# A three-block transformer stack on one core: new transfer times and a new priority table in the planner that orders the instructions

**Profile.** How to read it: one execution, slowest core, us unless ns; L and a number is a source line. 1 busy time by engine, 2 the same in 40 slices (tenths; PEclk the granted TensorE clock), 3 DMA queues, 4 the chain that set the end, 5 groups by cost and what they waited for, 6 DMA issues and landing times. The chain is left out here.

```text
span 2300.6 us, 51723 instructions
## 1 busy us (share of the span) xinstructions
PE 1884.8 (82%) x21385; PEld 1280.5 (56%) x21385; DVE 1554.9 (68%) x3419; ACT 801.2 (35%) x1298; POOL 594.2 (26%) x561
## 2 busy tenths in 40 slices
PE   3899999999999998788888888787767877778785
PEld 2566666666666656354455456676644544445454
DVE  5745555554545546566666667888888888887874
ACT  0333333333333332243344343433333434344342
POOL 1322222222222202011111111224433434333334
PEclk7999999999999999899999998877778878787786
DMA  4000000000000001222222224333212211122110
GB/s 150 1 1 1 1 1 1 1 1 1 1 2 1 1 1 29 70 49 55 55 66 64 48 62 91 88 98 91 65 45 53 42 42 42 44 63 45 41 32 10
DMA packets 167464, 89.54 MB, mean 39 GB/s; under 512 B 9393, under 2 KB 165810, under 8 KB 166978
## 3 DMA queue, kind: packets, MB, share of 16 engines
q1 hardware_dynamic: 167010, 85.70, 15.7%
q0 software_dynamic: 224, 0.54, 0.1%
HBM read 46.36 MB, written 39.85 MB: 37 GB/s over the span
## 5 line engine op out<-in xcount | busy, mean ns | idle before, releaser
L1252 PE MATMUL slots<-band_r 64*64 64x64 bf16 (+4 forms) x5120 | 420.9, 280 | 108.6 <-DVE nmx L1135 61.6
L1007 ACT ACTIVATE probs<-slots 128x1024 f32<-128x1024 f32 (+1 forms) x416 | 357.4, 891 | 413.0 <-PE slots L1252 409.4
L1135 DVE TENSOR_REDUCE nmx<-slots 128x8 f32<-128x1024 f32 (+2 forms) x352 | 407.6, 1214 | 102.6 <-PE slots L1252 102.3
L1252 PEld LDWEIGHTS slots<-band_r 64*128 64x128 bf16 (+2 forms) x5120 | 201.0, 129 | 311.0 <-issue 138.3
L1178 DVE SCALAR_TENSOR_TENSOR rope_part<-slots,bias_qk,rope_band 128x256 f32<-128x256 f32 x512 | 212.5, 478 | 195.3 <-PE slots L1252 171.1
L1252 PE MATMUL slots<-mask,ident_bf 128*128 128x256 bf16 (+1 forms) x896 | 230.0, 340 | 75.7 <-DMA band_r<-scratch 50.2
L1252 PE MATMUL ctx_ps<-probs,band_va 64*32 64x64 f32 (+4 forms) x5120 | 253.7, 326 | 16.0 <-ACT ctxT L927 10.7
L906 POOL TENSOR_TENSOR band_r<-rope_part 128x512 f32<-128x512 f32 x128 | 164.8, 1287 | 275.4 <-DVE rope_part L1178 275.4
L864 POOL TENSOR_TENSOR rstd<-var_eps,minus_half 128x2 f32<-128x2 f32 x128 | 88.7, 697 | 544.8 <-DVE var_eps L1048 541.5
L1252 PE MATMUL slots<-nmT,pick 64*128 64x256 bf16 (+2 forms) x2560 | 219.6, 244 | 0.1
L1252 PE MATMUL slots<-xT,band_qk 128*128 128x256 f32 x1536 | 201.1, 288 | 7.6 <-DVEq L1184 5.4
(11 more groups left out here) (171 smaller groups left out, 2871.4 us busy)
## 6 DMA issues: line engine op xcount, KB each, us to landing
band_r<-scratch SPq DMA_DIRECT2D x192, 192.0 KB
scratch<-parts SPq DMA_DIRECT2D x96, 192.0 KB, 2.2
scratch<-parts SPq DMA_DIRECT2D x96, 128.0 KB, 2.1
scratch<-parts SPq DMA_DIRECT2D x96, 64.0 KB, 1.8
x<-in_x SPq DMA_DIRECT2D x16, 128.0 KB, 2.6
out<-x SPq DMA_DIRECT2D x16, 128.0 KB, 1.8
band_r<-in_band_qk_a SPq DMA_DIRECT2D x1, 1024.0 KB, 6.4
band_r<-in_band_qk_b SPq DMA_DIRECT2D x1, 1024.0 KB, 8.1
```

The lines of the kernel that those rows point to most:

```text
L1007: nc.scalar.activation(probs[:, g % 2, step[2], :, 0:width], slot(u, step).rearrange("p (a n) -> p a n", a=2)[:, :, 0:width], ACT.Exp, sca ...
L1135: nc.vector.tensor_reduce(dst, src, axis=AX.X, op=ALU.max, negate=True).then_inc(free_sem(u, step), 1)
L1252: return nc.tensor.matmul(o, lhsT, rhs, start=start, stop=stop, skip_group_check=shared)
```

**Timings so far.**

- median of 3 runs: 2307.32 us (2299.85 to 2311.41)
- profiled execution: 2302.39 us, span 2300.6 us
- TensorE (PE) busy: 1884.8 us, 82%
- VectorE (DVE) busy: 1554.9 us, 68%
- ScalarE (ACT) busy: 801.2 us, 35%
- GpSimd (POOL) busy: 594.2 us, 25.8%
- mean granted TensorE clock: 0.892

**Reference program.**

```python
x = x + attn_band(_layernorm(x))     # 16 heads x 64, window 128, rope, biases
x = x + ffn_int8(_layernorm(x))      # 384 hidden, silu gate
x = x + attn_causal(_layernorm(x))   # 16 heads x 8, causal, rope
x = x + ffn_int8(_layernorm(x))
x = x + attn_chunk(_layernorm(x))    # 16 heads x 8, chunks of 64, rope
x = x + ffn_fp4(_layernorm(x))       # 352 hidden, inputs, weights and hidden quantised in blocks of 16
x = x + attn_lowrank(_layernorm(x))  # 16 heads x 8, projected to rank 32, biases
x = x + ffn_fp4(_layernorm(x))
```

**Patch.** Two modelled times of the SyncE queue are set to other values, 3.2 to 7.6 us for "stack" and 0.1 to 0.5 us for the store of the output. All values of the priority table `LEAD` are replaced, and `PER_UNIT` goes from 0.0005 to 0.006. No instruction is added, removed or altered; the order on each engine, and the slots, are computed from these numbers.

```diff
-        "res": [("dve", 0.34), ("sp", 0.1)] if kind == "end" else [("dve", 1.63), ("pool", 0.64)],
+        "res": [("dve", 0.34), ("sp", 0.5)] if kind == "end" else [("dve", 1.63), ("pool", 0.64)],
...
-        "stack": [("sp", 3.2)],
+        "stack": [("sp", 7.6)],
...
 LEAD = {
     "pe": {
-        "tail": {"band": 0.036, "causal": -0.066, "chunk": 0.048, "lowrank": 0.147},
-        "finish": {"causal": -0.38, "chunk": -0.164, "lowrank": 0.08, "end": -0.048},
-        "forward": {"causal": -0.243, "chunk": 0.183, "lowrank": 0.15, "end": -0.153},
-        "operands": {"band": 19.904, "causal": 0.469, "chunk": 0.14, "lowrank": 3.336},
-        "maxima": {"band": 20.176, "causal": 2.522, "chunk": -0.131, "lowrank": -0.325},
-        "back": {"band": -0.382, "causal": 0.129, "chunk": 0.078, "lowrank": -0.468},
+        "tail": {"band": -0.503, "causal": -0.255, "chunk": 0.981, "lowrank": 15.22},
+        "finish": {"causal": -0.337, "chunk": -0.56, "lowrank": 1.385, "end": 0.112},
+        "forward": {"causal": -0.161, "chunk": 24.55, "lowrank": 0.818, "end": 0.51},
+        "operands": {"band": -0.483, "causal": -0.421, "chunk": 11.347, "lowrank": 60.496},
+        "maxima": {"band": 10.037, "causal": -0.282, "chunk": -0.358, "lowrank": 0.866},
+        "back": {"band": -0.672, "causal": -0.476, "chunk": 0.677, "lowrank": -0.532},
     },
...
     "dve": {
-        "tail": {"band": 0.472, "causal": 39.851, "chunk": 0.328, "lowrank": 0.291},
-        "finish": {"causal": -10.812, "chunk": -4.851, "lowrank": -0.063, "end": -0.297},
-        "forward": {"causal": -2.56, "chunk": 22.795, "lowrank": 0.155, "end": -0.001},
-        "operands": {"band": -6.302, "causal": -49.256, "chunk": 0.257, "lowrank": 0.205},
-        "maxima": {"band": -46.374, "causal": 26.385, "chunk": 0.005, "lowrank": 0.278},
+        "tail": {"band": 59.742, "causal": 54.181, "chunk": 19.498, "lowrank": -7.424},
+        "finish": {"causal": -82.002, "chunk": -16.43, "lowrank": -37.078, "end": -26.763},
+        "forward": {"causal": 18.632, "chunk": 26.689, "lowrank": -2.926, "end": -18.009},
+        "operands": {"band": -36.096, "causal": -94.079, "chunk": -2.75, "lowrank": -6.923},
+        "maxima": {"band": -42.637, "causal": 42.565, "chunk": 39.849, "lowrank": -3.377},
     },
...
-PER_UNIT = 0.0005
+PER_UNIT = 0.006
```

More of the change, by code:

```diff
@@ L283 @@
+        "finish": {"causal": -0.337, "chunk": -0.56, "lowrank": 1.385, "end": 0.112},
[3 more added lines that the diff above has]
+        "back": {"band": -0.672, "causal": -0.476, "chunk": 0.677, "lowrank": -0.532},
     },
     "act": {
-        "tail": {"band": 10.476, "causal": 17.966, "chunk": 26.744, "lowrank": 30.64},
@@ L286 @@
[L286 to L289, removed]
+        "tail": {"band": 3.455, "causal": 42.497, "chunk": 51.929, "lowrank": 26.17},
+        "finish": {"lowrank": 6.475, "end": 7.14},
+        "forward": {"causal": 3.556, "chunk": 44.439, "lowrank": 10.148, "end": 5.016},
@@ L290 @@
+        "operands": {"band": -10.602, "causal": -29.725, "chunk": -3.899, "lowrank": -18.377},
+        "back": {"band": 3.542, "causal": 12.035, "chunk": -32.757, "lowrank": 4.727},
     },
     "dve": {
-        "tail": {"band": 0.472, "causal": 39.851, "chunk": 0.328, "lowrank": 0.291},
-        "finish": {"causal": -10.812, "chunk": -4.851, "lowrank": -0.063, "end": -0.297},
-        "forward": {"causal": -2.56, "chunk": 22.795, "lowrank": 0.155, "end": -0.001},
-        "operands": {"band": -6.302, "causal": -49.256, "chunk": 0.257, "lowrank": 0.205},
@@ L297 @@
     },
     "pool": {
[L299 to L302, removed]
+        "tail": {"band": -66.417, "causal": -51.969, "chunk": -39.539, "lowrank": -34.928},
+        "finish": {"causal": -20.338, "chunk": -21.865, "lowrank": -32.24, "end": -33.727},
@@ L303 @@
+        "forward": {"lowrank": 10.324, "end": -18.015},
+        "operands": {"band": -15.661, "causal": -12.068, "chunk": -13.374, "lowrank": -2.313},
     },
 }
-PER_UNIT = 0.0005
+PER_UNIT = 0.006
 def released_by(u, step):
```

**After the run.** Change in run time: -1.2%.

The changed kernel takes 2277.89 us (median of 4 runs, 2274.76 to 2281.75) against 2304.57 us (4 runs) before: the ratio is 0.9879, 95% interval 0.9854 to 0.9905, a gain of 26.7 us. The profiled execution took 2281.75 us.

What follows compares the result with a forecast made beforehand. It took TensorE as busiest in the band and causal stretches, VectorE as pacing the chunked and low-rank ones. 2307 us less 33 us of transfer waits gave 2274 us, 2235 to 2312 us in 8 of 10 cases.

Steps and rivals of the forecast that it cites:

- The round trip was counted as 7.2 us where its queue alone takes 7.7: Small operands' trip: old plan 3.2 us queue plus 4.0 us until data; 4.4 us short for each of 48 units.
- Time moves only through waits, and through what the clock does with them: Whole kernel: no instruction changes its work, only order and slots, so only waits and TensorE's clock can move the time.
- Of the waits, two thirds come off the end, 33 us: Causal stretch: of 15 TensorE waits for transfers, 50.2 us, about two thirds, 33 us, go from the end.
- The rest turns into waits for VectorE's maxima: The remainder of the 50.2 us becomes waits for VectorE's maxima, because the gap-filling work is missing later.
- The table's larger leads let VectorE's heavy late work begin sooner: Chunked and low-rank operands: larger leads in the new table may start VectorE's heavy late work sooner; no gain counted.
- A plan that knows the true time puts other work there: Causal stretch: scores put too early stand 3.3 us each for transfers; a correct plan fills that time with other work.
- The strongest way to the other side: Band or late VectorE stretch: reordering adds 1 us in each of 80 units, less the 33 us, giving 2354 us.

**Why the prediction was right.**

The main cause of the gain of 26.7 us is that TensorE no longer waits for the round trip of the small attentions' operands through DRAM. In the old order the first scores came to their place before the data, 17 times for 54.6 us; in the new order that wait is gone. With the old order kept and only the trip made shorter, the kernel took 2266.06 us against 2314.58 us on the same chip, a ratio of 0.9781, with no new table. With the new order kept, the same shorter trip gave 2276.31 us, which is 2 us under the change itself by time and 10 us by the ratios to the kernel before (0.9838 against 0.9879, with intervals that overlap). A trip made some 4 us longer, in most causal and chunked units, cost the new order only 8 to 10 us in all (2286.33 us against 2277.89, 0.9921 against 0.9879). So the old order paid for the trip and the new one hides it, all or nearly all.

- *The round trip was counted as 7.2 us where its queue alone takes 7.7.* Right: in the trip that was followed, the first score began 12.6 us after the first transfer, near the 11.6 us that the new numbers give (7.6 and 4.0).
- *Time moves only through waits, and through what the clock does with them.* Right for the waits. The clock falls at them, but its part in the sum is small: TensorE's busy time fell by 5.6 us in all (1884.8 to 1879.2), since what the clock gained in the causal stretch it lost in part elsewhere (0.86 to 0.78 from 1440 to 1536 us). Around one such wait in the kernel before, first the score that ends it on TensorE's timeline, then slices of 4 us (engines' busy us, then the granted clock):

```profile
1269.38 1.01 PE L1252 MATMUL slots<-mask,ident_bf 128*128 128x512 bf16 x2 [3.82 <-DMA band_r<-scratch]
```

```profile
1264.00:1268.00 4.00, 1.47 (x20) 0.65 (x18) 0.76 (x2) 2.11 (x4) 0.00 (x0) 0.91 0.93 152
1268.00:1272.00 4.00, 2.62 (x16) 0.78 (x18) 1.03 (x1) 0.00 (x0) 0.00 (x0) 0.50 0.01 2
1272.00:1276.00 4.00, 3.70 (x32) 1.15 (x28) 3.72 (x5) 0.00 (x0) 0.00 (x0) 0.74 0.00 0
1276.00:1280.00 4.00, 3.45 (x35) 2.58 (x36) 3.66 (x8) 1.41 (x2) 0.00 (x0) 1.00 0.00 0
```

  After 3.82 us of standing, the granted clock is 0.50, the lower of the two levels (1.2 GHz), and TensorE runs the first scores, which VectorE needs next, at that rate until it is back at 1.00. In slices of 4 us the clock falls below 1.00 at 12 of the 15 waits of the causal stretch. In the kernel after, the clock is 1.00 from 1056 to 1344 us. The Trainium skill, "TensorE: Matmul & The Clock Gate", section "HAM oscillation — how this bites in real kernels", tells of the same thing, a clock that falls anew at every wait for data in a loop; this trace agrees, with the 0.50 above and the 12 waits of 15.
- *Of the waits, two thirds come off the end, 33 us.* That waits come off and part of the gain is lost again was right, and the size a little off: 26.7 us were measured. With the old order and the short trip, 32.3 us of the 54.6 us of waits went, and the kernel gained 48.5 us by the medians on its chip and 31.2 us between the profiled executions; so a wait is worth at least about its length on the path. That the clock adds to it is not shown: TensorE's busy time fell by only 4.4 us there (1884.8 to 1880.4).
- *The rest turns into waits for VectorE's maxima.* The waits came, but they are not shown to be where the time went. TensorE's waits for slots that the maxima (the row maxima of the scores) free rose by 41.4 us in all (72.7 to 83.4, and 1.3 to 32.0 for the slots of the context's transposes), where the forecast had about 17. The 32.0 us lie between 1440 and 1824 us, and there VectorE's lead over the old run grew by 7.5 us. It had gained 27.3 us of work from 960 to 1344 us, and lost 9.3 us from 1344 to 1440 us and 10.9 us from 1824 to 2208 us; the span ended 20.9 us earlier. Why it lost them there was not tested.
- *The table's larger leads let VectorE's heavy late work begin sooner; nothing was put on that.* The work did begin sooner: the first matmul with the weights of the last fp4 product (`fp_d`) starts at 1474.2 us instead of 1595.1. VectorE's gain of 7.5 us from 1440 to 1824 us was given back by 2208 us, so that putting nothing on it did no harm to the sum.
- *How near 33 us came to 26.7 us is in part luck.* With the trip short in both, the old order was faster than the new one by 10 us (2266.06 and 2276.31 us), while it still had 22.3 us of waits for transfers: the new order is the worse one but for the transfers. The forecast had a larger gain from the transfers and this loss in one factor, two thirds, which no row gave.
- *A plan that knows the true time puts other work there.* This step was too simple. With the true times and the old table the waits for transfers did fall, to 21.3 us, but the kernel took 2373.13 us, 2.6% more than before; with the new table and the old times it took 2452.34 us, 6.0% more, with the waits back at 54.1 us. The gain needs both: the time that makes the planner leave room, and priorities that go with that time.
- *The strongest way to the other side: the order stands a little more at each step, to 2354 us.* The changed kernel did not come out that way, though its order is 10 us worse with the trip out of play. The new times with the old table did, at 2373.13 us.

**What to carry to other kernels.**

When a fixed order comes from a model, look in the trace for the waits that the model says can't be there; here one understated transfer showed as the same wait 15 times in the causal stretch. To learn what such a wait is worth before the order is searched again, keep the order and shorten the transfer. A corrected time can need new priorities to be of use: here either half of this change alone made the kernel slower, by 2.6% and 6.0%.

**What the runs showed of the hardware that was not expected.**

In the trip that was followed, the ten transfers kept the queue busy for 7.7 us, and the first score could begin only 4.9 us after the queue was through (1126.31 to 1131.21 us). The Trainium skill, "DMA: Bandwidth & Descriptors", section "Rules for kernel authors", advises to issue a transfer early and wait for it late; the 9.9 us between queue and score in the kernel after are that. Standing for data costs the clock as well, and the cost differs. In the kernel before, after a wait of 3.82 us, the granted clock was at 0.50 in one slice of 4 us and back at 1.00 two slices later. With the new table and the old times, after a wait of 3.42 us, it was 0.57 from 1248 to 1252 us, 0.50 in the next three slices, with TensorE busy 3.56, 3.81 and 3.48 us of each 4, and 1.00 only from 1268 us. There TensorE stood for transfers 8 times, 27.5 us in all, from 1152 to 1440 us, and the clock granted over that stretch was 0.77; the kernel before, with 7 such waits and 19.5 us in the same stretch, had 0.89 to 0.93, and the changed kernel, with none, 1.00 from 1152 to 1344 us and 0.87 from there to 1440. Why the clock stayed low longer in the one than in the other was not settled.
